# Four gathers of a step spread between GpSimd's other work, in an attention kernel for recommendation

### What does this kernel compute?

```python
B, NUM_NUM, NUM_CAT, VOCAB = (2048, 13, 26, 1250)
E, L, H = (64, 3, 2); F = NUM_NUM + NUM_CAT; D = E // H
def _interact(x, wq, wk, wv, wo, wres):          # x: (b, 39, 64)
    Q, K, V = ((x @ w.T).reshape(b, f, H, D) for w in (wq, wk, wv))
    scores = jnp.einsum('bqhd,bkhd->bhqk', Q, K) / jnp.sqrt(jnp.float32(D))
    attn = jax.nn.softmax(scores, axis=-1)
    out = jnp.einsum('bhqk,bkhd->bqhd', attn, V).reshape(b, f, e)
    return out @ wo.T + x @ wres.T
num_emb = num_features[:, :, None] * W_num[None] + b_num[None]
cat_emb = cat_tables[jnp.arange(NUM_CAT), cat_features]
x = jnp.concatenate([num_emb, cat_emb], axis=1)
for l in range(L):
    x = _interact(x, W_Q[l], W_K[l], W_V[l], W_O[l], W_Res[l])
return jax.nn.sigmoid((x.reshape(b, -1) @ W_final.T + b_final).squeeze(-1))
```

### Which lines change?

GpSimd issues the same four gathers for `ahead3`. Gather 2 stays first; gather 3 is moved behind the numeric embeddings; gathers 0 and 1 stay behind `multiply_skip`. Ahead of gather 0, GpSimd now waits for `sub_ready[0]` of chunk `this`, and ahead of gather 1 for `sub_ready[1]` of chunk `past1`; the second wait on `x_turned`, whose count the first one of the step has already seen, is dropped.

```diff
                         if ahead3 >= 2:
                             pool.wait_ge(x_turned, ahead3 - 1)
-                        gather(ahead3, range(NT // 2, NT))
+                        gather(ahead3, (2,))
                     if ahead2:
                         multiply_numbers(ahead2)
                         add_bias(ahead2)
+                    if ahead3:
+                        gather(ahead3, (3,))
                     if past2 is not None:
                         multiply_skip(past2)
                     if ahead3 is not None and ahead3 >= 2:
 
-                        pool.wait_ge(x_turned, ahead3 - 1)
-                        gather(ahead3, range(NT // 2))
+                        if this is not None:
+                            pool.wait_ge(sub_ready[0], this + 1)
+                        gather(ahead3, (0,))
+                        if past1 is not None:
+                            pool.wait_ge(sub_ready[1], past1 + 1)
+                        gather(ahead3, (1,))
                     if past2 is not None:
                         multiply_worth(past2)
```

### What does the profiler show before the change?

The page is one execution under the profiler, slowest core; times in us unless marked ns, Lnnn a source line. Parts: engine busy times, 40 slices in busy tenths (PEclk is TensorE's granted clock), DMA queues, the critical chain, the costliest instruction groups (busy, mean ns, idle before and its releaser), DMA issues.

```text
span 278.9 us, 7152 instructions; the slowest of 8 cores (267.6 to 278.9 us)
## 1 busy us (share of the span) xinstructions
PE 251.5 (90%) x2655; PEld 232.4 (83%) x2655; DVE 220.6 (79%) x624; ACT 223.4 (80%) x556; POOL 154.2 (55%) x187
## 2 busy tenths in 40 slices
PE   4386999999999999999999999999999999999841
PEld 4375989998898889988998989899888899998731
DVE  6442658879888899798898987998889889898761
ACT  2225598989898899898998989899889899998750
POOL 6886537366484675754855747558467454112230
PEclk9996899999999999999999999999999999999985
DMA  3000000000000000000000000000000000000000
GB/s 72 12 14 14 10 10 11 6 12 8 8 6 9 12 9 8 12 7 10 6 12 11 7 8 9 8 10 10 9 14 6 8 6 2 1 2 4 0 0 0
DMA packets 3651, 2.66 MB, mean 10 GB/s; under 512 B 2230, under 2 KB 3490, under 8 KB 3618
## 3 DMA queue, kind: packets, MB, share of 16 engines
q0 software_dynamic: 2752, 1.73, 3.6%
q1 hardware_dynamic: 617, 0.28, 0.5%
q10 hardware_dynamic: 249, 0.20, 0.4%
HBM read 2.20 MB, written 0.00 MB: 8 GB/s over the span
## 4 chain that ended last, share of the span: by engine, by line
PE 82%; issue 5%; ACT 4%; DVE 4%; DMA 2%; POOL 2%; another core or an unknown queue 1%; POOLq 0%; DVEq 0%; ACTq 0%
PE ps_s L371 20%; PE ps_y L386 14%; PE ps_val L321 11%; PE ps_t L362 7%; PE ps_y L321 6%; PE ps_key L339 6%; PE ps_key L343 5%; PE ps_key L340 5%; PE ps_worth L321 5%; DMA tok_cat<-in_tables,row_sb 1%; PE ps_x L312 1%; POOL tok_cat L214 1%; ACT probs L609 1%; ACT mix L601 1%; DMA cat_sb<-in_cat 1%
## 5 line engine op out<-in xcount | busy, mean ns | idle before, releaser
L214 POOL DMA_INDIRECT tok_cat<-in_tables,row_sb x86 | 84.8, 986 | 29.0 <-issue 19.0
L252 POOL TENSOR_TENSOR gain<-probs,worth 78x468 f32<-78x468 f32 (+1 forms) x22 | 30.5, 1385 | 85.2 <-ACT worth L529 85.2
L371 PE MATMUL ps_s<-keys,x_diag 128*78 128x78 f32 x774 | 67.7, 238 | 6.0 <-issue 5.2
L371 PEld LDWEIGHTS ps_s<-keys,x_diag 128*78 128x78 f32 x774 | 61.8, 153 | 10.8 <-issue 8.4
L601 ACT ACTIVATE mix<-ps_t,same 117x312 f32<-117x312 f32 (+1 forms) x132 | 60.7, 523 | 4.3 <-PE ps_t L362 4.2
L694 DVE TENSOR_REDUCE top<-ps_s 78x6 f32<-78x234 f32 x129 | 45.4, 390 | 19.9 <-PE ps_s L371 19.4
L609 ACT ACTIVATE probs<-probs 78x468 f32<-78x468 f32 (+1 forms) x66 | 38.2, 584 | 21.6 <-DVE probs L701 16.1
L676 DVE TENSOR_REDUCE den<-probs 78x12 f32<-78x468 f32 (+1 forms) x66 | 40.9, 623 | 13.5 <-ACT probs L609 12.1
L386 PE MATMUL ps_y<-mix,vals 117*64 117x117 f32 x688 | 45.0, 272 | 1.1 <-issue 0.5
L701 DVE TENSOR_TENSOR probs<-ps_s,top 78x234 f32<-78x234 f32 x129 | 45.0, 387 | 0.1
L339 PE MATMUL ps_key<-x_hi,key_hi 128*128 128x234 f32 (+1 forms) x132 | 42.3, 320 | 1.2 <-ACT x_hi L529 1.2
(11 more groups left out here) (105 smaller groups left out, 489.6 us busy)
## 6 DMA issues: line engine op xcount, KB each, us to landing
tok_cat<-in_tables,row_sb POOLq DMA_INDIRECT x86
key_in<-in_w_key ACTq DMA_DIRECT2D x1, 144.0 KB, 2.8
val_in<-in_w_val SPq DMA_DIRECT2D x1, 144.0 KB, 3.2
res_w<-in_wres_t SPq DMA_DIRECT2D x2, 32.0 KB
num_in<-in_num ACTq DMA_DIRECT2D x1, 52.4 KB
fin_in<-in_w_fin SPq DMA_DIRECT2D x1, 41.8 KB
cat_sb<-in_cat SPq DMA_DIRECT2D x1, 27.1 KB
fin_b<-in_b_fin ACTq DMA_DIRECT2D x1, 0.3 KB
```

The source lines that it names most:

```text
L214: pool.indirect_dma_start(out=tok_cat[:, c, n // T, n % T, :], out_offset=None, in_=tab_rows, in_offset=bass.IndirectOffsetOnAxis(ap=row_s ...
L371: last = nc.tensor.matmul(ps_s[0:QROWS, k:k + H * F], x_diag[n][:, g, j, :, :].rearrange("p t q -> p (t q)"), keys[n][:, g, j, :, :].rearr ...
```

### How long did it take before?

| | |
|---|---|
| time, median of 3 | 281.77 us (279.43 to 283.42) |
| the profiled execution | 281.94 us; span 278.9 us on core 5, the slowest |
| spans of cores 0 to 3 | 268.9, 268.3, 267.6, 268.5 us |
| spans of cores 4 to 7 | 274.9, 278.9, 273.3, 275.3 us |
| granted clock, median of each die | 0.978 and 0.977 |
| PE, DVE, ACT, POOL busy | 90%, 79%, 80%, 55% of the span |
| chain that ended last | PE 82%, issue 5%, ACT 4%, DVE 4%, DMA 2%, POOL 2% |
| POOL gathers, L214 | 86, 84.8 us busy, 986 ns each |
| POOL `gain`, L252 | 30.5 us busy, 85.2 us idle before it, for ACT `worth` |
| DVE `top`, L694 | 45.4 us busy, 19.9 us idle before it, 19.4 of them for PE `ps_s` |

### What was expected?

TensorE was taken to bound a loop step, busy 10.62 us of 10.62. Gains of 2 us from VectorE's probabilities and some 1.5 us from fewer meetings gave 278.3 us, range 270 to 285.

### Did it help?

Change in run time: +3.3%.

The changed kernel takes 292.73 us (median of 10 runs, 288.14 to 293.54) against 281.54 us for the kernel before (10 runs); the ratio is 1.033, with a 95% interval of 1.027 to 1.040. It is slower. (Whatever the kernel, some executions are some per cent slower on one die; ratios go by the other executions alone, medians by all.) The profiled execution took 292.05 us, with a span of 290.2 us on core 7.

What follows compares the result with a forecast made beforehand.

Steps and rivals of the forecast that it cites:

- In the steady loop neither new wait should last: Steady loop: the awaited subtractions lie several microseconds ahead of the gathers, so neither wait lasts; at the ramp they may.
- In about seven steps of ten a gather and layer 0's first maximum meet badly: Layer 0's first maximum on VectorE, slowest core: beside a gather it starts late, making about 13 long steps, 0.78 us each.
- The last gather keeps its place to within some tenths of a microsecond, which may or may not be enough to get clear; likeliest, 1.5 us come back from fewer meetings: Last gather against layer 0's maximum: partly clear gives some 1.5 us; clear in all, 10 us (271), chance one in three.
- 0.22 us less for VectorE's probabilities in each step gives back 2 us: VectorE's probabilities, freed of GpSimd's first numeric operation: 0.22 us less per step, at most 4.2 us over 19, 2 us counted.
- The strongest way to a slower kernel: the moved gather meets the probabilities, 289 us: Moved gather beside VectorE's probabilities: a gather took 1.89 us instead of 0.96; 0.4 us in each of 19 steps, 289 us.

### Why was the prediction wrong?

*Main cause.* On four of the eight cores a semaphore update of TensorE that comes a little over a microsecond after the start of a GpSimd gather, or behind the start of the second of a close pair, is held until about when the DMA packets of a gather move. Moving one gather (gather 3) behind the numeric embeddings put the last two gathers of the step, which follow each other closely, 0.12 us earlier against TensorE. The update behind layer 0's scores, on which VectorE sits idle, then came 1.44 instead of 1.32 us after the start of the first of the two. Before, it was let go about 2.1 us after that start, when the first gather's packets had run; in 12 of 15 steps of core 5 of the changed kernel it was let go only after 2.9 us, with the second's: 1.4 to 1.5 us late, where it had been 0.8 us late or hardly at all. Its mean lateness went from 0.65 to 1.32 us, and the mean step of core 5 from 11.22 to 11.74 us; over some 19 full steps that is about 10 us, as much as the span of core 5 grew (278.9 to 289.0) and nearly the 11.2 us between the medians (281.5 to 292.7). That the hold comes from the gathers is shown: with them replaced by plain DMAs of the same shape the kernel took 270.1 us. That their place decides is shown too: with the last two a microsecond later, behind TensorE's worth projection, it took 275.2 us.

*In the steady loop neither new wait should last.* Right: the two waits without the move gave a ratio of 1.0004, and the move without them gave 291.3 us.

*In about seven steps of ten a gather and layer 0's first maximum meet badly.* The place was right and the size nearly so: the update is 0.8 us late in such a step, and the step 0.68 us longer, not 0.78. The mechanism was left open there, and it decides what a shift does: the gather doesn't keep VectorE's instruction from running (with the last two gathers a microsecond later, the maxima started at 125.98 us inside a gather from 125.41 to 126.40); it keeps TensorE's update from arriving. The sign of it was in the trace of before: TensorE's scores had ended at 150.13 us, 0.81 us before the maximum began, and cores 0 to 3, with the same instructions, had no such gap.

*The last gather keeps its place to within some tenths of a microsecond, which may or may not be enough to get clear; likeliest, 1.5 us come back from fewer meetings.* This is the step that failed: instead of fewer or shorter waits the shift brought longer ones, and 11 us were lost where 1.5 us were to come back. I weighed only the shift that helps. The shift was 0.12 us, and it came from GpSimd itself: its addition of the bias no longer ran beside VectorE's probabilities and took 0.45 us instead of 0.75, so that the last two gathers started 5.65 us after the multiplication that opens GpSimd's round, not 5.92. The shift moved the update's release from the first gather's packets to the second's. A memset of 0.21 us ahead of the two gathers put them 0.14 us later again and took away every hold over 1.2 us. The kernel then took 283.7 and 285.5 us in two executions, some 8 us less than the changed one, and 288.5 and 289.8 us in two in which core 7 above all was longer. That leaves some 3 us over the kernel before even in the lower two; the three steps in fifteen whose update came at once in the kernel before are held there too, and why isn't settled.

*0.22 us less for VectorE's probabilities in each step gives back 2 us.* They did fall, from a mean of 698 to 632 ns. It gave nothing: on the undisturbed core 1 the step is 10.69 us before and after, for TensorE is busy in all of it, and VectorE's wait for scores grew by most of what it had saved (5.2 to 6.8 us in 100 us). The term should have been zero. (The row of 0.63 us was not quite alone either: GpSimd's next multiplication began 0.17 us after it.) The Trainium skill, in "SBUF — State Buffer", section "SBUF: two separate sides", has the port pair shared by VectorE and GpSimd as an exclusive lock that the loser of the two waits out; this trace agrees in kind: VectorE's operation took 0.85 us where GpSimd's multiplication had begun first and ran on beside it for 0.34 us, and 0.63 to 0.64 us where it had not.

*The strongest way to a slower kernel: the moved gather meets the probabilities, 289 us.* They do meet, at 105.75 and 105.92 us on core 7, and both keep their length, 0.99 and 0.64 us. The price came from a gather at the start of the kernel (8.79 us) that took 1.89 us; why that one was long is open. The kernel got slower another way.

The Trainium skill, in "Perfetto Trace Analysis", section "Tensor Engine Instruction (MATMUL, LD_WEIGHTS)", says that the shown end of a matmul is a model, and that its semaphore update is pushed only after PSUM has acknowledged the write. That fits what is seen in one respect, that TensorE's row looks finished while its update is outstanding; the runs put a number on the gap, 0.01 to 0.02 us undisturbed and up to 1.92 us beside a gather. What blocks it isn't shown by any run here, nor whether the update alone is held or the write of the scores with it.

### What carries over to other kernels?

When an engine idles "for TensorE" although TensorE's row ended long before, look at the same instruction on a core of the other die and at when the semaphore changed: the delay may be in the update and not in any engine's work. A gather that is off the critical path can still set the pace by where it falls against the updates that someone waits for at once; place gathers against those updates (here behind TensorE's worth projection, 275.2 us instead of 292.7) or issue them as plain DMAs where the addresses allow it, and judge a new order on the slowest core only. A shift of a tenth of a microsecond can be worth 8 us when it repeats in every step, and it can come from an operation that merely got shorter.

### What did the runs show of the hardware that was not expected?

- Of the updates on record TensorE's alone are held, by up to 1.92 us; those of VectorE, ScalarE and GpSimd on the same cores land within 0.014 us. The trace of these cores lacks some updates of every engine, on the undisturbed die nearly none.
- Several held updates are let go together: on core 7 those that ended at 109.05, 109.76 and 110.48 us landed at 110.64, 110.72 and 110.79, when the DMA packets of the gather issued at 108.86 were moving (110.37 to 110.96).
- Counted over the four slow cores of each kernel with gathers, between 60 and 230 us: in the first 0.95 us after the start of a lone gather, or of the first of a close pair, all 872 recorded updates of TensorE passed at once; behind a lone gather 226 of 228 were held at 1.18 to 1.29 us; after the start of the second of a pair 783 of 796 were held at 0.1 to 1.4 us, and none of 551 from 1.7 to 2.6 us.
- The edges aren't sharp: 1.32 us after the first gather the same update was held in twelve steps and passed in three, and other updates at 1.1 and 1.25 us after the first of a pair passed.
- It is one die of the two, and not always the same: cores 4 to 7 in the result and in two of the experiments, cores 0 to 3 in those on another chip. Gathers of that length (0.95 to 0.99 us) ran on all eight cores. Why one die is spared is open.
